# A token tower on one core: VectorE's order within a pipeline step turned

## The chip, the core and the metric

One of the eight cores of a Trainium2 chip runs the kernel. The metric is the device time of one execution in microseconds (us); the time given for a kernel is the median of its runs. The engines are TensorE (PE: matrix products and transposes into PSUM), VectorE (DVE), ScalarE (ACT: activations), GpSimd (POOL: elementwise work and gathers) and SyncE (SP: transfers). Each engine runs its own list of instructions in order, and the lists are tied together by semaphores.

## The reference, cut to what matters

16384 tokens (128 rows of 128) go through three blocks, each with 64 features. "norm" is the layer norm: subtract the mean, multiply by the reciprocal root of variance plus 1e-5.

```
item = emb[id];  geo = geo_table[id];  vis = visit_table[id]
h1 = item + 0.1 * mask * (norm(gelu([gelu(item Wi + bi), gelu(geo Wg + bg), gelu(vis Wv + bv)] Wf + bf)) * gamma + beta)
x2 = norm(h1)                                        # second norm
h2 = h1 + softmax(q k^T / 4) v  Wo + bo              # 4 heads of 16, within a row of 128 tokens
x3 = norm(h2)                                        # third norm
w  = x3 wr + br;  the 511 tokens of 1024 with the largest w are routed
out = h2 + x3 + (routed ? (gelu(x3 W1 + b1) W2 + b2) * w : 0)
```

In the program a row of 128 tokens takes the place of a batch entry in the attention and in the routing (the 63 largest of 128 are kept, `KEEP`).

## The kernel before, in words

The 128 rows are worked in 32 groups of 4 (`GB`), 128 tokens on the partitions and 4 x 64 features side by side. The order is written out by hand: `pipeline` calls a function `step(i, ...)` for each engine, 34 to 37 steps in all, of which steps 4 to 27 are a loop (two steps a turn) and the others are unrolled. In step i each engine works on five groups at once:

- a = i + 2: gather, the three embedding products, the first norm and the first residual (R<-s,u, line 709), then the second norm's statistics (st2);
- b = i + 1: the second norm's moments (mv2, ve2), its centred rows (c2) and scaled rows (x2), and the projections q, k and v;
- c = i: the scores and their maxima (line 612, four instructions, one a head);
- e = i - 1: the product of probabilities and values, its division (rsum, o), the output projection (line 774 on TensorE);
- d = i - 2: the attention residual (line 624: R + psum, signalled as h2), the third norm (st3, mv3, ve3, c3, x3), the routed layer and its sum Y (line 603), the routing weight W (line 716).

A norm goes over two engines: VectorE takes statistics (`stats`, line 507), moments (line 514, then ve at line 517) and centred rows (line 525); GpSimd takes the power -1/2 (`rstd`, line 313: rs2 from ve2 and so on); VectorE multiplies (`scale`, line 529). GpSimd also makes u (line 324), what is added to the first norm's rows.

What ties the step together around the change: TensorE may transpose the maxima (line 908) and project q and k into the banks of the scores (lines 915 and 920) only when all four maxima of the step are done. The item and geo product (line 871) uses the PSUM bank from which the residual reads, so it waits for h2 of group a - 4. The visit product (line 878) uses the bank from which Y is read. In step 30 (`NG - 2`) VectorE also runs four rounds of the top-k search (`rounds`, lines 557 and 558), behind the W sum, and in step 31 the rest of it; after that the routed sums and the stores follow.

Of the kernel before, what the change touches and what calls it, by code (L numbers as in the profile page):

```python
# [79 lines left out]
def build(nc, ids, table, packed, out):  # L80
    with ExitStack() as ctx:
# [107 lines left out]
        def wait(eng, name, per, g, k=None, alone=False):  # L189

            k = per if k is None else k
            if type(g) is int:
                if g < 0:
                    return
                if g >= NG:
                    g, k = NG - 1, per
            eng.wait_ge(S[name], g * per + k)  # L200
            if alone and type(g) is not int:
                eng.sem_inc(passed, 1)
# [8 lines left out]
        def on(g):  # L211

            return type(g) is not int or 0 <= g < NG

        def of(tile, g):

            return tile[:, bass.ds(g * GB, GB)]
# [15 lines left out]
        def late(i):  # L233

            return type(i) is int and i >= NG
# [21 lines left out]
        def wo_bank(e):  # L257
            return bank[3] if late(e + 1) else bank[6]
# [213 lines left out]
        def _(dve):  # L472
# [31 lines left out]
            def stats(src, st, done, g):  # L504

                for b in range(GB):
                    last = dve.bn_stats(st[:, b, :], src(b))  # L507
                last.then_inc(S[done], 1)

            def moments(st, mv, ve, st_done, mv_done, ve_done, g):  # L510

                wait(dve, st_done, 1, g, alone=True)
                for b in range(GB):
                    last = dve.bn_aggr(mv[:, b, :], st[:, b, :])  # L514
                last.then_inc(S[mv_done], 1)
                wait(dve, mv_done, 1, g)
                dve.tensor_scalar(ve[:, :], mv[:, :, 1], LN_EPS, None, ALU.add  # L517
                                  ).then_inc(S[ve_done], 1)
# [5 lines left out]
            def center(dst, src, mv, done):  # L524
                dve.tensor_tensor(dst[:, :, :], src, over_features(mv[:, :, 0]), ALU.subtract
                                  ).then_inc(S[done], 1)
# [59 lines left out]
            def add_routed(n):  # L586

                first, count = DVE_SUMS[n]
                part = slice(first, first + count)
                if n in ACT_SCALES:  # L590
                    dve.wait_ge(act_scaled, ACT_SCALES.index(n) + 1)
                else:
                    dve.tensor_tensor(Y[:, part, :], Y[:, part, :],
                                      coef[:, part].unsqueeze(2).to_broadcast([P, count, D]),
                                      ALU.mult).then_inc(scaled, 1)
                    dve.wait_ge(scaled, n + 1 - sum(m < n for m in ACT_SCALES))
                dve.tensor_tensor(R[:, part, :], R[:, part, :], Y[:, part, :], ALU.add
                                  ).then_inc(summed, 1)

            def ffn_out(d):  # L600
# [4 lines left out]
                    w["b2"].unsqueeze(1).to_broadcast([P, GB, D]), ALU.add  # L605
                ).then_inc(S["y_ready"], 1)

            def maxima(c, heads):

                for h in heads:  # L610
                    wait(dve, "s_ready", HEADS, c, h + 1)
                    dve.tensor_reduce(neg_max[:, GB * h:GB * h + GB],  # L612
                                      bank[h].rearrange("p (b k) -> p b k", b=GB),
                                      AX, ALU.max, negate=True).then_inc(S["max_ready"], 1)

            def step(i, odd, half):
                a, b, c, e, d = i + 2, i + 1, i, i - 1, i - 2
                if on(i + 3):
                    dve.tensor_copy(idx[1 - odd][:, :], of(idx_all, i + 3)
                                    ).then_inc(S["idx_ready"], 1)  # L620
                if on(d):

                    wait(dve, "wo_ready", 1, d)
                    dve.tensor_tensor(of(R, d), of(R, d),  # L624
                                      wo_bank(d)[:, 0:GB * D].rearrange("p (b d) -> p b d", b=GB),
                                      ALU.add).then_inc(S["h2_ready"], 1)
                if on(b):
                    moments(st2, mv2, ve2, "st2_ready", "mv2_ready", "ve2_ready", b)
                    center(c2, of(R, b), mv2, "c2_ready")
                if on(d):  # L630
                    wait(dve, "h2_ready", 1, d, alone=True)
                    stats(kept(d), st3, "st3_ready", d)
                if on(c):
                    maxima(c, (0,))
                if on(d):
                    moments(st3, mv3, ve3, "st3_ready", "mv3_ready", "ve3_ready", d)
                    center(c3, of(R, d), mv3, "c3_ready")
                if on(c):
                    maxima(c, (1,))
                if type(i) is int and i == NG - 2:  # L640
                    take_weights(0)
                if on(b):
# [2 lines left out]
                    ends(dve, "xt_ready", 1, b - 1)  # L645
                    wait(dve, "c2_ready", 1, b)
                    scale(x2, c2, rs2, "x2_ready")
                if on(c):
                    maxima(c, (2, 3))
                if late(i):  # L650
                    add_routed(1 if i == NG else 4)
                if on(d):
                    wait(dve, "rs3_ready", 1, d)
                    ends(dve, "r_ready", 1, d - 1)
                    ends(dve, "x3t_ready", 1, d - 1)
                    wait(dve, "c3_ready", 1, d)
                    scale(x3, c3, rs3, "x3_ready")
                if on(e):

                    pv = bank[5][:, :].rearrange("p (b h d) -> p b h d", b=GB, h=HEADS)  # L660
                    wait(dve, "pb_ready", 1, e)
                    dve.reciprocal(rsum[:, :, :], pv[:, :, :, HD]).then_inc(S["rsum_ready"], 1)
                    wait(dve, "rsum_ready", 1, e)
                    ends(dve, "ot_ready", 1, e - 1)
                    dve.tensor_tensor(
                        o[:, :, 0:D].rearrange("p b (h d) -> p b h d", h=HEADS), pv[:, :, :, 0:HD],
                        rsum[:, :, :].unsqueeze(3).to_broadcast([P, GB, HEADS, HD]), ALU.mult
                    ).then_inc(S["o_ready"], 1)
# [42 lines left out]
                if on(a):  # L711
                    wait(dve, "h1_ready", 1, a, alone=True)
                    stats(kept(a), st2, "st2_ready", a)
                if on(d):
                    wait(dve, "xw_ready", 1, d)
                    dve.tensor_reduce(of(W, d), xw[:, :, :], AX, ALU.add
                                      ).then_inc(S["w_ready"], 1)
# [32 lines left out]
        def _(pe):  # L750
# [80 lines left out]
            def step(i, odd, half):  # L831
# [41 lines left out]
                if on(a):  # L873

                    wait(pe, "vt_out", 1, a)
                    ends(pe, "y_ready", 1, a - 5)
                    for n in range(2):
                        last = mm(bank[7][:, n * P:(n + 1) * P],
                                  w["w_vi"][0:GB * VD, n * P:(n + 1) * P], vi_in[0:GB * VD, :],
                                  start=True, stop=True)  # L880
                    last.then_inc(S["vi_ready"], 1)
# [155 lines left out]
```

## Time and profile before

| what | value |
|---|---|
| median of 3 runs | 540.36 us (538.9 to 540.62) |
| profiled execution | 538.05 us, span 536.1 us |
| mean granted TensorE clock | 0.941 of full speed |
| busy: TensorE | 467.7 us (87%) |
| busy: VectorE | 436.1 us (81%) |
| busy: ScalarE | 373.8 us (70%) |
| busy: GpSimd | 344.4 us (64%) |

The span is the time from the first to the last instruction of the profiled execution. A busy share is an average over the whole span; which engine sets the end is read from the chain of waits, which is followed back from the last instruction. A row of the timeline has the start, the duration, the engine, the line and the tiles; in brackets stands how long the engine stood idle before it and what released it. Instructions of one engine may overlap by a little in the timeline, since the next starts while the last results are written.

### The profile page before, as it was taken

What the parts mean: (1) busy time and instruction counts of PE and PEld (TensorE: products, weight loads), DVE (VectorE), ACT (ScalarE), POOL (GpSimd) and SP (SyncE); (2) the same over time, 40 slices, a digit from 0 to 9 for tenths busy, and PEclk for the clock granted to TensorE, in tenths of its full rate; (3) what the DMA queues carried; (4) which work ended last, traced back from release to release, by engine and by line L of the source; (5) the groups of instructions that cost most, each with busy time, mean ns of one, the idle gap of its engine ahead of it and who ended that gap; (6) DMA issues with size and microseconds to landing.
All of it is one profiled execution on the core that took longest, in us unless ns stands there. A gap on an engine that the chain in (4) does not pass through costs nothing.

```text
span 536.1 us, 16134 instructions
## 1 busy us (share of the span) xinstructions
PE 467.7 (87%) x5636; PEld 362.9 (68%) x5636; DVE 436.1 (81%) x1657; ACT 373.8 (70%) x630; POOL 344.4 (64%) x410
## 2 busy tenths in 40 slices
PE   0678798999999999999999999999998999977753
PEld 0356577777777777777777777777776777755642
DVE  1257778788888898888888888888897889877787
ACT  0336577877777788888887777777787878743630
POOL 5477566676667777667777676676766777321664
PEclk9979899999999999999999999999999999986555
DMA  3112111111111111111111111111111112000344
GB/s 107 23 25 28 22 26 25 26 26 24 22 19 19 19 20 21 24 24 24 24 24 24 24 24 24 20 19 20 18 21 21 24 24 24 1 2 3 79 117 117
DMA packets 23716, 15.80 MB, mean 29 GB/s; under 512 B 18832, under 2 KB 21520, under 8 KB 23568
## 3 DMA queue, kind: packets, MB, share of 16 engines
q0 software_dynamic: 6144, 9.97, 13.2%
q1 hardware_dynamic: 17552, 5.58, 3.8%
q8 instruction: 11, 0.18, 0.1%
q14 instruction: 9, 0.07, 0.1%
HBM read 11.08 MB, written 4.19 MB: 28 GB/s over the span
## 4 chain that ended last, share of the span: by engine, by line
DVE 39%; PE 21%; issue 20%; POOL 11%; ACT 3%; DVEq 3%; DMA 2%; POOLq 0%; ACTq 0%
DVE st L507 7%; DVE neg_max L612 6%; POOL rs L313 6%; DVE mv L514 5%; DVE s L529 4%; PE psum L915 4%; POOL G L305 3%; DVE rm L704 2%; PE psum L920 2%; DVE R L709 2%; PE psum L927 2%; DVE x L529 2%; ACT prob L464 2%; PE psum L863 2%; PE psum L908 1%
## 5 line engine op out<-in xcount | busy, mean ns | idle before, releaser
L313 POOL TENSOR_TENSOR rs<-ve,minus_half 128x4 f32<-128x4 f32 x96 | 101.1, 1053 | 102.6 <-DVE ve L517 102.0
L305 POOL DMA_INDIRECT G<-table,idx x128 | 125.2, 978 | 40.3 <-issue 36.6
L612 DVE TENSOR_REDUCE neg_max<-psum 128x4 f32<-128x512 f32 x128 | 84.1, 679 | 3.1 <-PE psum L863 3.1
L784 PE MATMUL psum<-wt,hid 128*128 128x64 f32 x512 | 68.8, 291 | 2.0 <-ACT hid L457 2.0
L784 PEld LDWEIGHTS psum<-wt,hid 128*128 128x128 f32 x512 | 64.5, 205 | 5.9 <-ACT hid L457 2.4
L464 ACT ACTIVATE prob<-psum 128x512 f32<-128x512 f32 x128 | 66.1, 603 | 0.9 <-PE psum L826 0.6
L863 PE MATMUL psum<-k_s,q_s 32*128 32x128 f32 x1024 | 38.7, 288 | 10.9 <-ACT prob L464 10.8
L863 PEld LDWEIGHTS psum<-k_s,q_s 32*128 32x128 f32 x1024 | 32.9, 191 | 18.1 <-issue 12.2
L464 ACT ACT_TABLE_LOAD x32 | 41.1, 1283 | 5.9 <-PE psum L826 5.4
L457 ACT ACT_TABLE_LOAD x31 | 39.8, 1283 | 7.7 <-PE psum L951 7.2
L457 ACT ACTIVATE hid<-psum,wt 128x512 f32<-128x512 f32 x64 | 40.5, 683 | 5.4 <-PE psum L951 5.0
L672 DVE TENSOR_SCALAR k_s<-psum,wt 128x512 f32<-128x512 f32 x32 | 24.0, 751 | 24.6 <-PE psum L920 24.6
L507 DVE BATCH_NORM_STATS2 st<-R 128x6 f32 (+1 forms) x256 | 39.2, 216 | 5.3 <-DVE R L709 3.2
L871 PE MATMUL psum<-ig_in,wt 128*128 128x512 f32 x64 | 37.7, 673 | 6.2 <-DVE R L624 3.3
L951 PE MATMUL psum<-x3t,wt 64*128 64x256 f32 x256 | 39.0, 426 | 1.1 <-ACT x3t L451 0.5
L418 ACT ACT_TABLE_LOAD x30 | 38.5, 1283 | 0.5
L826 PE MATMUL psum<-q_s,k_s 32*128 32x128 f32 x1024 | 38.1, 285 | 0.7 <-DVE o_t L680 0.7
L430 ACT ACTIVATE fused<-psum,wt 128x256 f32<-128x256 f32 x32 | 15.2, 474 | 32.8 <-PE psum L892 32.8
L418 ACT ACTIVATE cat<-psum,wt 128x512 f32<-128x512 f32 x32 | 22.0, 687 | 22.0 <-PE psum L871 22.0
L808 PE MATMUL psum<-prob,V 128*32 128x128 f32 x1024 | 36.3, 285 | 0.0
L514 DVE BATCH_NORM_AGGREGATE mv<-st 128x2 f32<-128x6 f32 x384 | 35.4, 153 | 0.2
L826 PEld LDWEIGHTS psum<-q_s,k_s 32*128 32x128 f32 x1024 | 31.8, 187 | 5.2 <-DMA q_s<-max_t 0.8
(112 smaller groups left out, 1069.3 us busy)
## 6 DMA issues: line engine op xcount, KB each, us to landing
out<-R SPq DMA_DIRECT2D x11, 256.0 KB, 2.9
G<-table,idx POOLq DMA_INDIRECT x128
wt<-packed SPq DMA_DIRECT2D x1, 1028.0 KB, 5.1
out<-R SPq DMA_DIRECT2D x2, 512.0 KB, 4.1
q_s<-max_t SPq DMA_DIRECT2D x32, 8.0 KB
out<-R SPq DMA_DIRECT2D x2, 128.0 KB, 2.6
ids_sb<-ids SPq DMA_DIRECT2D x1, 64.0 KB, 1.9
```

What stands on the lines that cost most here:

```text
L305: pool.indirect_dma_start(G[par][:, b, :], None, table, bass.IndirectOffsetOnAxis(ap=idx[par][:, b:b + 1], axis=0),).then_inc(gathered[par ...
L313: pool.tensor_tensor(rs[:, :], ve[:, :], minus_half[:, :], ALU.pow).then_inc(S[dst], 1)
L418: act.activation(cat[:, :], bank[6][:, :], ACT.Gelu, bias=w["b_ig"]).then_inc(S["cat_ready"], 1)
L457: act.activation(by_row(hid[:, m, :]), two_banks((ffn_bank(d), ffn_bank(d) + 1), m), ACT.Gelu_apprx_tanh, bias=w["b_1"][:, m:m + 1]).then_ ...
L464: act.activation(prob[:, :, h, :], bank[h].rearrange("p (b q) -> p b q", b=GB), ACT.Exp, scale=SCALE).then_inc(S["prob_ready"], 1)
L507: last = dve.bn_stats(st[:, b, :], src(b))
L514: last = dve.bn_aggr(mv[:, b, :], st[:, b, :])
L612: dve.tensor_reduce(neg_max[:, GB * h:GB * h + GB], bank[h].rearrange("p (b k) -> p b k", b=GB), AX, ALU.max, negate=True).then_inc(S["max ...
L784: last = mm(bank[ffn_bank(d) + 1][:, s * D:(s + 1) * D], hid[:, m, slot(s)[0]], w["w_2"][:, m * D:(m + 1) * D], start=(m == 0), stop=(m == 1))
L826: last = mm(bank[h][:, tok], k_s[odd][rows, tok], q_s[odd][rows, tok], start=True, stop=True, tile_position=(ROW * h, 0))
L863: last = mm(bank[h][:, tok], q_s[odd][rows, tok], k_s[odd][rows, tok], start=True, stop=True, tile_position=(ROW * h, 0))
L951: mm(bank[ffn_bank(d) + r][:, m * 2 * P:(m + 1) * 2 * P], w["w_1"][rows, m * P:(m + 1) * P], x3t[rows, :], start=True, stop=True, tile_pos ...
```

## The change

On VectorE the attention residual of a group is added at the end of the step before (group e = i - 1 of step i instead of group d = i - 2 of the step after), behind the second norm's statistics of group a. Behind it come, in the same step, the second norm's moments and centred rows and the third norm's statistics, which stood at the next step's head. The third norm's moments and centred rows move ahead of the first maximum, its scaled rows (x3) from behind the last maxima to ahead of the third. For the last groups (`late`) the residual stays at the step's head. TensorE's visit product waits for Y by a wait of its own in the loop, since Y now comes behind the residual.

```diff
+            def residual(d):
+
+                wait(dve, "wo_ready", 1, d)
+                dve.tensor_tensor(of(R, d), of(R, d),
+                                  wo_bank(d)[:, 0:GB * D].rearrange("p (b d) -> p b d", b=GB),
+                                  ALU.add).then_inc(S["h2_ready"], 1)
...
-                if on(d):
-
-                    wait(dve, "wo_ready", 1, d)
-                    dve.tensor_tensor(of(R, d), of(R, d),
...
-                if on(b):
-                    moments(st2, mv2, ve2, "st2_ready", "mv2_ready", "ve2_ready", b)
-                    center(c2, of(R, b), mv2, "c2_ready")
-                if on(d):
+                if on(d) and late(i):
+                    residual(d)
                     wait(dve, "h2_ready", 1, d, alone=True)
                     stats(kept(d), st3, "st3_ready", d)
-                if on(c):
-                    maxima(c, (0,))
                 if on(d):
                     moments(st3, mv3, ve3, "st3_ready", "mv3_ready", "ve3_ready", d)
                     center(c3, of(R, d), mv3, "c3_ready")
+                if on(c):
+                    maxima(c, (0,))
                 if on(c):
                     maxima(c, (1,))
...
-                if on(c):
-                    maxima(c, (2, 3))
-                if late(i):
-                    add_routed(1 if i == NG else 4)
                 if on(d):
                     wait(dve, "rs3_ready", 1, d)
...
                     scale(x3, c3, rs3, "x3_ready")
+                if on(c):
+                    maxima(c, (2, 3))
+                if late(i):
+                    add_routed(1 if i == NG else 4)
...
                 if on(a):
                     wait(dve, "h1_ready", 1, a, alone=True)
                     stats(kept(a), st2, "st2_ready", a)
+                if on(e) and not late(i + 1):
+                    residual(e)
+                if on(a):
+                    moments(st2, mv2, ve2, "st2_ready", "mv2_ready", "ve2_ready", a)
+                    center(c2, of(R, a), mv2, "c2_ready")
+                if on(e) and not late(i + 1):
+                    wait(dve, "h2_ready", 1, e, alone=True)
+                    stats(kept(e), st3, "st3_ready", e)
                 if on(d):
                     wait(dve, "xw_ready", 1, d)
...
-                    ends(pe, "y_ready", 1, a - 5)
+                    wait(pe, "y_ready", 1, a - 5)
```

VectorE before the change, from a step's first residual R<-s1,u over the next step's head (a row is line, operation, written tile, read tiles, shape, count):

```order
L709 TENSOR_TENSOR R<-s1,u 128x256
L507 BN_STATS st2<-R 128x6 x4
L716 TENSOR_REDUCE W<-xw 128x4
L603 TENSOR_TENSOR Y<-psum,wt 128x256
L619 COPY idx0<-idx_all 128x4
L624 TENSOR_TENSOR R<-R,psum 128x256
L514 BN_AGGR mv2<-st2 128x2 x4
L517 TENSOR_SCALAR ve2<-mv2 128x4
L525 TENSOR_TENSOR c2<-R,mv2 128x256
L507 BN_STATS st3<-R 128x6 x4
L612 TENSOR_REDUCE neg_max<-psum 128x4
```

VectorE after the change, the same place:

```order
L708 TENSOR_TENSOR R<-s1,u 128x256
L507 BN_STATS st2<-R 128x6 x4
L611 TENSOR_TENSOR R<-R,psum 128x256
L514 BN_AGGR mv2<-st2 128x2 x4
L517 TENSOR_SCALAR ve2<-mv2 128x4
L525 TENSOR_TENSOR c2<-R,mv2 128x256
L507 BN_STATS st3<-R 128x6 x4
L723 TENSOR_REDUCE W<-xw 128x4
L603 TENSOR_TENSOR Y<-psum,wt 128x256
L626 COPY idx0<-idx_all 128x4
L514 BN_AGGR mv3<-st3 128x2 x4
```

The attention residual R<-R,psum, the moments, c2 and st3 have moved ahead of W, Y and the idx copy.

VectorE before the change, further on in the same step, around the maxima (neg_max):

```order
L525 TENSOR_TENSOR c3<-R,mv3 128x256
L612 TENSOR_REDUCE neg_max<-psum 128x4
L529 TENSOR_TENSOR x2<-c2,rs2 128x256
L612 TENSOR_REDUCE neg_max<-psum 128x4 x2
L529 TENSOR_TENSOR x3<-c3,rs3 128x256
L662 RECIPROCAL rsum<-psum 128x16
```

VectorE after the change, the same place:

```order
L525 TENSOR_TENSOR c3<-R,mv3 128x256
L619 TENSOR_REDUCE neg_max<-psum 128x4 x2
L529 TENSOR_TENSOR x2<-c2,rs2 128x256
L529 TENSOR_TENSOR x3<-c3,rs3 128x256
L619 TENSOR_REDUCE neg_max<-psum 128x4 x2
L661 RECIPROCAL rsum<-psum 128x16
```

Two maxima instead of one stand behind c3, and x3 stands ahead of the last two instead of behind them.

VectorE before the change, the end of step 30 (the rounds of the top-k search, of which there are four pairs):

```order
L716 TENSOR_REDUCE W<-xw 128x4
L557 MAX top<-wt_rank 112x8
L558 MATCH_REPLACE left<-top,wt_rank 112x128
...
L603 TENSOR_TENSOR Y<-psum,wt 128x256
L624 TENSOR_TENSOR R<-R,psum 128x256
L507 BN_STATS st3<-R 128x6 x4
L612 TENSOR_REDUCE neg_max<-psum 128x4
```

VectorE after the change, the same place:

```order
L611 TENSOR_TENSOR R<-R,psum 128x256
L507 BN_STATS st3<-R 128x6 x4
L723 TENSOR_REDUCE W<-xw 128x4
L557 MAX top<-wt_rank 112x8
L558 MATCH_REPLACE left<-top,wt_rank 112x128
...
L603 TENSOR_TENSOR Y<-psum,wt 128x256
L514 BN_AGGR mv3<-st3 128x2 x4
```

The residual of group 29 and its statistics stand ahead of W and the rounds instead of behind them.

## Rows read from the trace of the kernel before

**Rows 1.** The page, part 4: the chain that ended last, by engine.

```profile
DVE 39%; PE 21%; issue 20%; POOL 11%; ACT 3%; DVEq 3%; DMA 2%; POOLq 0%; ACTq 0%
```

**Rows 2.** The chain in order of time: start, duration, engine, written tile, line.

```profile
270.70 1.21 DVE neg_max L612 x2
...
273.94 0.24 PE psum L941 x2
...
274.32 0.63 DVE st L507 x4
```

**Rows 3.** Timeline of VectorE over one step of the loop.

```profile
264.39 0.43 DVE L709 TENSOR_TENSOR R<-s,u 128x256 f32 x1
...
265.51 0.42 DVE L716 TENSOR_REDUCE W<-xw 128x256 f32 x1
...
266.19 0.43 DVE L619 COPY idx<-idx_all 128x4 int32 x1
266.54 0.41 DVE L624 TENSOR_TENSOR R<-R,psum 128x256 f32 x1
...
267.27 0.17 DVE L517 TENSOR_SCALAR ve<-mv 128x4 f32<-128x4 f32 x1
267.42 0.43 DVE L525 TENSOR_TENSOR c<-R,mv 128x256 f32<-128x256 f32 x1
...
270.62 1.28 DVE L612 TENSOR_REDUCE neg_max<-psum 128x4 f32<-128x512 f32 x2
271.82 0.41 DVE L529 TENSOR_TENSOR x<-c,rs 128x256 f32<-128x256 f32 x1
...
273.42 0.75 DVE L672 TENSOR_SCALAR k_s<-psum,wt 128x512 f32<-128x512 f32 x1 [0.56 <-PE psum L920]
...
278.80 0.42 DVE L709 TENSOR_TENSOR R<-s,u 128x256 f32 x1
```

**Rows 4.** Timeline of GpSimd over the same step.

```profile
265.87 0.73 POOL L324 TENSOR_TENSOR u<-u,G 128x256 f32<-128x256 f32 x1 [0.18 <-POOL u L319]
...
269.62 1.01 POOL L313 TENSOR_TENSOR rs<-ve,minus_half 128x4 f32<-128x4 f32 x1 [0.89 <-DVE ve L517]
```

**Rows 5.** Timeline of VectorE in the unrolled start-up.

```profile
26.59 0.16 DVE L619 COPY idx<-idx_all 128x4 int32<-128x4 int32 x1
...
27.12 0.43 DVE L517 TENSOR_SCALAR ve<-mv 128x4 f32<-128x4 f32 x1
27.47 0.41 DVE L525 TENSOR_TENSOR c<-R,mv 128x256 f32<-128x256 f32 x1
```

**Rows 6.** Timeline of GpSimd in the start-up.

```profile
26.81 0.72 POOL L324 TENSOR_TENSOR u<-u,G 128x256 f32<-128x256 f32 x1
```

**Rows 7.** Timeline of TensorE over the step of rows 3.

```profile
267.09 1.10 PE L871 MATMUL psum<-ig_in,wt 128*128 128x512 f32 x2 [0.19 <-DVE R L624]
268.03 0.61 PE L878 MATMUL psum<-vi_in,wt 96*128 96x128 f32 x4
...
271.95 0.33 PE L908 MATMUL psum<-wt,neg_max 128*128 128x128 f32 x1 [0.16 <-DVE neg_max L612]
...
278.83 0.51 PE L774 MATMUL psum<-wo_part,o_t 65*128 65x64 bf16 x12
```

**Rows 8.** Timeline of VectorE at the end of step 30 and in step 31.

```profile
479.17 0.41 DVE L716 TENSOR_REDUCE W<-xw 128x4 f32<-128x256 f32 x1
...
482.05 0.28 DVE L558 MATCH_REPLACE8 left<-top,left 112x128 f32<-112x128 f32 x1
...
483.40 0.42 DVE L624 TENSOR_TENSOR R<-R,psum 128x256 f32<-128x256 f32 x1
...
486.43 0.69 DVE L612 TENSOR_REDUCE neg_max<-psum 128x4 f32<-128x512 f32 x1 [1.97 <-PE psum L863]
...
490.18 0.26 DVE L662 RECIPROCAL rsum<-psum 128x16 f32<-128x16 f32 x1
```

**Rows 9.** Timeline of TensorE at the same place.

```profile
482.72 0.65 PE L774 MATMUL psum<-wo_part,o_t 65*128 65x64 bf16 x12
```

More of the change, by code:

```diff
@@ L620, in step @@
                                     ).then_inc(S["idx_ready"], 1)
-                if on(d):
-                    wait(dve, "wo_ready", 1, d)
-                    dve.tensor_tensor(of(R, d), of(R, d),
-                                      wo_bank(d)[:, 0:GB * D].rearrange("p (b d) -> p b d", b=GB),
-                                      ALU.add).then_inc(S["h2_ready"], 1)
-                if on(b):
-                    moments(st2, mv2, ve2, "st2_ready", "mv2_ready", "ve2_ready", b)
-                    center(c2, of(R, b), mv2, "c2_ready")
-                if on(d):
+                if on(d) and late(i):
+                    residual(d)
                     wait(dve, "h2_ready", 1, d, alone=True)
                     stats(kept(d), st3, "st3_ready", d)
-                if on(c):
-                    maxima(c, (0,))
                 if on(d):
```

## The prediction, made before the changed kernel was run

> **What bounds the kernel now.** I read the chain by engine first, then the chain in order of time over one steady step, then the timeline of VectorE, GpSimd and TensorE over that step, and last the start and the end of the kernel, where a loop's pattern does not hold.
>
> The page's chain is a VectorE chain with a piece of TensorE in every step [rows 1]. In order of time it goes through the last two maxima on VectorE, then TensorE alone (transpose of the maxima, the query and key projections, small transposes, until 274.18 us), then back to VectorE at the first norm's statistics at 274.32 [rows 2]. So a step has two parts. From those statistics to the last maximum VectorE works one instruction after another on the chain (it also waits for one power on GpSimd). From the last maximum to those statistics TensorE works, and what VectorE does then is free: it stands 0.56 us idle before the key copy k_s [rows 3].
>
> I count time in a step from the start of the first norm's result, R<-s,u, at 264.39; the next one starts at 278.80, so a step takes 14.41 us [rows 3]. The loop has 24 such steps. In the old order the idx copy starts at 1.80, the residual at 2.15, ve2 at 2.88, c2 at 3.03, the third maximum at 6.23 and x3 at 7.43 [rows 3]. x3 stands in the free part: it starts as the last maximum (270.62 + 1.28 = 271.90) ends.
>
> **The change, part by part.** No instruction is added on VectorE; six groups are moved. Instructions overlap a little: behind the ve2 of the start-up, which ends at 27.12 + 0.43 = 27.55, the next starts at 27.47, so one costs its duration less 0.08 us [rows 5].
>
> *x3 ahead of the last two maxima.* It leaves the free part and enters the chain: 0.41 - 0.08 = +0.33 us a step [rows 3]. Is its rs3 there? In the old order the power for rs3 runs from 269.62 to 270.63, 6.24 after R [rows 4], and the moments that it waits for move about 0.7 us forward (the first maximum, 0.6, now comes behind them), so rs3 is there at about 5.5, and x3 wants it at about 6.1. No wait is added.
>
> *Residual, moments, rows and the third sums at the step's end.* They keep their lengths and stay on the chain; what changes is what GpSimd does beside them. From 1.48 to 2.21 GpSimd makes u [rows 4]. In the old order the idx copy lies on it: it starts at 266.19, lasts 0.43 and ends at 266.62, when u has just ended at 266.60; the residual comes 0.35 behind it [rows 3, 4]. A copy that meets no such instruction takes 0.16 [rows 5]. In the new order the residual takes the place of the W sum (1.12) and the idx copy goes behind Y, to about 3.7, where GpSimd makes only a power. It then costs 0.16 - 0.08, say 0.10, and the chain gains 0.25.
>
> But ve2 moves onto u. From the residual to ve2 it is 267.27 - 266.54 = 0.73, so ve2 comes at 1.85, with u still running to 2.21. The start-up shows this pair: there ve2 starts at 27.12 inside u (26.81 to 27.53), takes 0.43, ends 0.02 behind u, and c2 starts 0.06 ahead of u's end [rows 5, 6]. In the step c2 then starts at 2.15, not at 1.85 + 0.15 = 2.00 [rows 3]: +0.15. The residual itself, with one input in PSUM, reaches 1.54, over the start of u; nothing in the old step shows it held, since it starts there 0.06 before u ends. I take nothing for that, with 0.26 as the upper end, the stretch of ve2 (0.43 against 0.17).
>
> The rows thus show an instruction on VectorE ending with the one on GpSimd. The Trainium skill, SBUF — State Buffer, section "Who interferes with whom", states that VectorE copies and tensor_scalars in a two-port mode and a GpSimd instruction exclude one another for a whole instruction; the idx copy and ve2 of these rows agree. By that rule the hold is exchanged, not removed, as in the sum here; if only copies were held, ve2 would go free and a step would cost 0.15 less.
>
> A step: 0.33 - 0.25 + 0.15 = +0.23 us. Its ends: 0.33 - 0.35 = -0.02, about nothing, if the copy costs nothing and ve2 is not held; 0.33 + 0.26 = 0.59 if the copy gains nothing and ve2 loses its full stretch. Over 24 steps +5.5, from 0 to 14.2. The first steps behind the start-up wait for TensorE anyway, and I count nothing there.
>
> *h2 earlier for TensorE.* The item and geo product waits 0.19 us for the residual [rows 7]. That wait goes, since the residual now ends at about 1.5 and TensorE comes at 2.5. But the product of the visit features, which starts at 268.03, 3.64 after R [rows 7], now waits for Y, which now comes behind the residual, c2, the third sums and W, at about 3.34, and takes 0.42 as the W sum does [rows 3]: 3.76. So TensorE is late by about 0.15 and not early by 0.19. It had 0.16 in hand before the transpose of the maxima [rows 7], and the maxima come 0.23 later: hidden. Its bounds are -0.19 a step, -4.6 in all, if TensorE bounds the step, and +0.15 x 24 = 3.6.
>
> *The wait for the output projection.* The residual now asks for it 1.12 after R, not 2.15. The projection starts at 278.83 and takes 0.51, so it ends 0.54 after R [rows 7]: 0.58 in hand. Behind the residual all of VectorE would stand.
>
> *The end.* In step 30 no first norm is left, and the residual of group 29 now stands ahead of the W sum, four rounds of the top-k search and Y. The old order ran W at 479.17 and the rounds to 482.33 while TensorE made the projection, which ends at 482.72 + 0.65 = 483.37; the residual followed at 483.40 [rows 8, 9]. Now VectorE stands from 479.2 to 483.4, and W, the rounds and Y (about 3.6 us) come behind the residual and its 0.5 us of sums: Y at about 487.6, the third moments and c3 to 488.7, the first maximum at 488.7 instead of 486.43 [rows 8]. x3 waits for its power, some 1.5 us behind ve3, until 489.9; the last maximum ends at about 491.5, and rsum comes at 491.5 instead of 490.18 [rows 8]. VectorE leads from there, so +1.35, between 0 and the whole idle piece, 483.40 - 479.17 = 4.2. Step 30 also has x3 ahead of its last maxima, and steps 32 and 33 have it ahead of routed sums: up to 0.33 each, 1.0 in all; I take 0.6.
>
> **Sum.** 5.5 + 1.35 + 0.6 = +7.45 us. The profiled execution took 538.05 us (span 536.1 and 1.95 around it): 545.5. It lies 2.3 below the median of the three runs, 540.36, on which the result will stand, so 547.8.
>
> **Rivals.**
> *Faster: TensorE bounds the step, by the wait for h2.* It is the busiest engine of the page, and a wait of its own goes. At 0.19 x 24 = 4.6 the time is 535.8. It holds if TensorE reaches the transpose of the maxima after the last maximum; the row shows it there 0.16 early, and the wait for Y takes the gain back. Chance 0.12.
> *No change: the exchange of holds pays for x3.* If ve2 is not held and the rounds hide behind TensorE's scores, a step costs 0.33 - 0.25 = 0.08 at most, 1.9 in all, and with a free copy nothing: 540.4 to 542.3. For it: holds are set by who comes first, and u may be pushed back instead. Against it: the start-up pair. Chance 0.13.
> *Slower by TensorE: the wait for Y sets the step.* Once TensorE's delay is over 0.16 + 0.23 = 0.39, that is Y ending after 4.0, each further 0.1 a step costs 2.4 us; 0.2 over, 552.6. Y's end is forecast at 3.76. Chance 0.10.
> *The change does not do what it says*: the projection is later than the residual's new place, VectorE stands there, and h2 is no earlier. It needs 0.58 us of delay on a TensorE stretch that starts together with VectorE's. Beyond that, each 0.1 a step is 2.4 us; at 0.1 over, 550.2. Chance 0.05.
>
> **How the numbers follow.** The forecast has 0.60, the two slower rivals 0.15, the others 0.13 and 0.12. A measurement of this kernel tells about 0.3%, 1.6 us, from no change: under 538.7 is faster (0.12), over 542.0 slower (0.75), and 0.13 lies between. The forecast's own range is 542.5 to 554, from a step of +0.06 with half the end's cost up to +0.45 with twice that cost. The range that holds eight of ten goes from 540.0 to 554.5 and leaves out the faster case and the far end.
>
> **What would show it.** A step near 14.65 us. x3 between x2 and the third maximum; the third maximum at about 6.45 after R; k_s idle about 0.8 and not 0.56. The idx copy 0.16 long, ve2 0.3 to 0.45 long and ending with u. No wait of TensorE for the residual, a small one for Y, a larger one for the maxima. At the end an idle piece of 4 us on VectorE before the residual of group 29, and the rounds behind it. I am wrong if the third maximum starts at 6.2 or earlier after R, if TensorE no longer waits for the maxima, or if the step is shorter than 14.41.

## The result and the profile after

| | before | after |
|---|---|---|
| median (8 runs each) | 539.72 us (538.46 to 540.62) | 546.95 us (545.31 to 547.52) |
| profiled execution | 538.05 us, span 536.1 us | 547.12 us, span 545.2 us |
| mean granted TensorE clock | 0.941 | 0.951 |

The ratio is 1.013 with a 95% interval of 1.0112 to 1.0148: the change makes the kernel 7.2 us slower. The forecast was 547.8 us, with +7.45 for the change.

The page after the change, parts 1 and 4 (busy time and share of the span; the chain that ended last, by engine):

```profile
PE 472.9 (87%) x5636; PEld 361.5 (66%) x5636; DVE 437.5 (80%) x1657; ACT 376.2 (69%) x630; POOL 347.0 (64%) x410
...
DVE 36%; PE 30%; issue 16%; POOL 9%; ACT 4%; DMA 2%; DVEq 2%; POOLq 0%; ACTq 0%; SPq 0%
```

VectorE is busy 437.5 us against 436.1 before: almost nothing was added to its work, its order costs. In the chain TensorE's share has risen from 21 to 30% [rows 1]; the step shows why.

VectorE over one step of the loop after the change (start, duration, line, tiles; idle time before it and its releaser in brackets), to be read against [rows 3]:

```profile
269.08 0.42 DVE L708 TENSOR_TENSOR R<-s,u 128x256 f32 x1 [0.16 <-DVE s L529]
...
270.21 0.42 DVE L611 TENSOR_TENSOR R<-R,psum 128x256 f32 x1
270.55 0.37 DVE L514 BATCH_NORM_AGGREGATE mv<-st 128x2 f32<-128x6 f32 x4
270.95 0.36 DVE L517 TENSOR_SCALAR ve<-mv 128x4 f32<-128x4 f32 x1
271.23 0.41 DVE L525 TENSOR_TENSOR c<-R,mv 128x256 f32<-128x256 f32 x1
...
272.40 0.41 DVE L603 TENSOR_TENSOR Y<-psum,wt 128x256 f32 x1
272.74 0.15 DVE L626 COPY idx<-idx_all 128x4 int32 x1
272.80 0.36 DVE L514 BATCH_NORM_AGGREGATE mv<-st 128x2 f32<-128x6 f32 x4
...
274.89 0.75 DVE L529 TENSOR_TENSOR x<-c,rs 128x256 f32<-128x256 f32 x2
275.56 1.28 DVE L619 TENSOR_REDUCE neg_max<-psum 128x4 f32<-128x512 f32 x2
...
278.36 0.75 DVE L671 TENSOR_SCALAR k_s<-psum,wt 128x512 f32<-128x512 f32 x1 [0.87 <-PE psum L927]
...
283.73 0.42 DVE L708 TENSOR_TENSOR R<-s,u 128x256 f32 x1
```

The step takes 283.73 - 269.08 = 14.65 us and the one beside it 14.59, 14.62 in the mean; before they took 14.41 and 14.34, 14.375 in the mean. So a step is 0.245 longer. x3 stands in one pair with x2, ahead of the third maximum, which comes 6.48 after R<-s,u instead of 6.23. The idx copy takes 0.15. ve2 is stretched to 0.36 and ends at 271.31, as GpSimd's u does:

```profile
270.57 0.73 POOL L324 TENSOR_TENSOR u<-u,G 128x256 f32<-128x256 f32 x1 [0.18 <-POOL u L319]
```

TensorE in the same step, with its weight loads (PEld), to be read against [rows 7]:

```profile
271.54 1.12 PE L878 MATMUL psum<-ig_in,wt 128*128 128x512 f32 x2
272.87 0.71 PE L885 MATMUL psum<-vi_in,wt 96*128 96x128 f32 x4 [0.21 <-DVE Y L603]
273.51 1.08 PE L815 MATMUL psum<-prob,V 128*32 128x128 f32 x32
...
276.90 0.33 PE L915 MATMUL psum<-wt,neg_max 128*128 128x128 f32 x1 [0.16 <-DVE neg_max L619]
...
272.87 0.52 PEld L885 LDWEIGHTS psum<-vi_in,wt 96*128 96x128 f32 x4 [1.03 <-DVE Y L603]
```

The item and geo product no longer waits for the residual, and the visit product now waits for Y. The weight loader waits with it: all four weight loads stand behind Y. In the kernel before, the first of the four was already loaded while the product ahead of it ran:

```profile
267.60 0.19 PEld L878 LDWEIGHTS psum<-vi_in,wt 96*128 96x128 f32 x1 [0.24 <-issue]
268.03 0.42 PEld L878 LDWEIGHTS psum<-vi_in,wt 96*128 96x128 f32 x3 [0.24 <-issue]
```

So the visit product takes 0.71 instead of 0.61. What follows it starts 273.51 - 269.08 = 4.43 after R, and started 4.18 after R before (268.57, the product of probabilities and values, less 264.39). TensorE is 0.25 later at that point, just as much as VectorE is at the third maximum, and its wait for the maxima is 0.16 as it was. In the step beside this one the rows show no such wait, neither before nor after the change. But there the chain has changed its way: before it ran through the last maxima in both steps (285.03, then the transpose at 286.28), after the change it leaves VectorE at Y and stays on TensorE up to the transpose and beyond (the chain in order of time):

```profile
287.05 0.42 DVE Y L603
...
287.61 0.68 PE psum L885 x4
...
291.46 0.33 PE psum L915
```

The last maximum ends at 290.13 + 1.28 = 291.41 in that step, 0.05 ahead of the transpose, so the two engines are level there and bound the loop together; in the step shown first VectorE does.

The end of step 30 and step 31 on VectorE, against [rows 8]:

```profile
489.96 0.42 DVE L611 TENSOR_TENSOR R<-R,psum 128x256 f32<-128x256 f32 x1 [4.02 <-PE psum L781]
...
490.94 0.40 DVE L723 TENSOR_REDUCE W<-xw 128x4 f32<-128x256 f32 x1
...
494.17 0.42 DVE L603 TENSOR_TENSOR Y<-psum,wt 128x256 f32<-128x256 f32 x1
...
495.32 1.28 DVE L619 TENSOR_REDUCE neg_max<-psum 128x4 f32<-128x512 f32 x2
...
505.69 0.28 DVE L582 COPY coef<-psum 128x112 f32<-128x112 f32 x1 [0.54 <-PE psum L808]
...
513.59 0.42 DVE L529 TENSOR_TENSOR x<-c,rs 128x256 f32<-128x256 f32 x1 [0.91 <-POOL rs L313]
```

The idle piece of 4 us stands ahead of the residual of group 29, with W, the rounds and Y behind it. From the last R<-s,u (473.33; before 466.33) to the coefficient copy 32.36 us pass, before 31.30 (497.63 - 466.33): +1.06. From the copy to the end of the span 39.5 pass, before 38.5: +1.0. There x3 stands ahead of the routed sums and waits 0.91 for its power, in step 32 as in step 33.

The two profiled spans differ by 9.1. From 106.23 (after: 108.11), the seventh R<-s,u, to the last but one, the loop takes 346.12 and 351.25: +5.1. The end behind it takes +2.1 (83.75 and 85.84). The other 1.9 lie in the start-up ahead of 106.23 and are none of the change's: the order of e6 below is the same up to there, and its profile reaches that R at 106.38. Repeats of one kernel lie up to 2 us apart (545.31 to 547.52 above), so where only a part of the kernel is in question its piece of the trace is compared and not the median.

### The profile page after: what moved, and what is told of

Read it like the earlier page. It is cut to its first block, busy times and chain, and to the rows that moved or that the text cites. A ratio compares the mean times of both kernels' runs of the same rounds, so it can differ in the third digit from the quotient of the medians.

```text
span 545.2 us, 16160 instructions
## 1 busy us (share of the span) xinstructions
PE 472.9 (87%) x5636; PEld 361.5 (66%) x5636; DVE 437.5 (80%) x1657; ACT 376.2 (69%) x630; POOL 347.0 (64%) x410
## 4 chain that ended last, share of the span: by engine, by line
DVE 36%; PE 30%; issue 16%; POOL 9%; ACT 4%; DMA 2%; DVEq 2%; POOLq 0%; ACTq 0%; SPq 0%
DVE st L507 7%; POOL rs L313 5%; DVE mv L514 4%; DVE neg_max L619 4%; DVE s L529 4%; PE psum L922 4%; PE psum L899 3%; PE psum L815 3%; DVE rm L703 2%; PE psum L927 2%; PE psum L897 2%; DVE R L708 2%; PE psum L934 2%; PE psum L885 2%; POOL G L305 2%
## 5 line engine op out<-in xcount | busy, mean ns | idle before, releaser
L619 DVE TENSOR_REDUCE neg_max<-psum 128x4 f32<-128x512 f32 x128 | 81.9, 681 | 0.9 <-PE psum L870 0.9
L507 DVE BATCH_NORM_STATS2 st<-R 128x6 f32 (+1 forms) x256 | 40.3, 214 | 4.2 <-issue 0.3
L418 ACT ACT_TABLE_LOAD x30 | 38.5, 1283 | 0.5
L885 PEld LDWEIGHTS psum<-vi_in,wt 96*128 96x128 f32 x128 | 18.3, 199 | 30.2 <-issue 16.3
L425 ACT ACTIVATE pv_t<-psum 128x512 f32<-128x512 f32 x32 | 19.1, 597 | 27.0 <-PE psum L815 27.0
```

The lines of the kernel that those rows point to most:

```text
L418: act.activation(cat[:, :], bank[6][:, :], ACT.Gelu, bias=w["b_ig"]).then_inc(S["cat_ready"], 1)
L619: dve.tensor_reduce(neg_max[:, GB * h:GB * h + GB], bank[h].rearrange("p (b k) -> p b k", b=GB), AX, ALU.max, negate=True).then_inc(S["max ...
```

## Experiments

Each is told against the kernel it was made from, "before" or "after". A step is the mean of the two steps of a turn of the loop, which differ by 0.04 to 0.2 us.

| kernel | step, us | median, us | ratio to before, 95% |
|---|---|---|---|
| before | 14.375 | 539.26 to 539.73 | 1 |
| after | 14.62 | 546.95 | 1.0112 to 1.0148 |
| e1: after, x3 back in the loop | 14.455 | 542.36 | 1.0004 to 1.0062 |
| e2: before, x3 ahead | 14.77 | 550.57 | 1.0137 to 1.0232 |
| e3: before, idx copy behind st3 | 14.205 | 536.10 | 0.9885 to 0.9944 |
| e4: after, W between residual and mv2 | 14.53 | 545.80 | 1.0071 to 1.0126 |
| e5: after, old end of step 30 | 14.62 | 546.88 | 1.0102 to 1.0153 |
| e6: after, x3 back in steps 32, 33 | 14.62 | 544.93 | 1.0076 to 1.0122 |
| e7: after, W and Y ahead of the residual | 14.715 | 549.41 | 1.016 to 1.0209 |
| e8: e3, mv3 and c3 ahead of the first maximum | 14.385 | 540.79 | 0.9999 to 1.0039 |
| e9: after, Y ahead of the residual | 14.52 | 544.26 | 1.0051 to 1.0116 |
| e10: e9, x3 back | 14.185 | 536.63 | 0.9907 to 0.9951 |
| e11: e4, x3 back | 14.31 | 539.23 | 0.9955 to 1.0007 |
| e12: e10, old end of step 30 | 14.18 | 534.88 | 0.9892 to 0.995 |

**x3's place, in both orders (e1, e2).** In e1 the last maxima of the loop stand ahead of x3 again:

```diff
+                if on(c):
+                    maxima(c, (2, 3))
                 if on(d):
...
                     scale(x3, c3, rs3, "x3_ready")
-                if on(c):
-                    maxima(c, (2, 3))
```

> The changed kernel with x3 put back behind the last two maxima in steps up to 31; the residual, moments and sums stay at the step's end. Theory 1, VectorE's chain alone sets the step: x3 gives back its 0.33 us in each of 24 steps, 7.9, and some 0.3 in steps 30 and 31: about 539. Theory 2, TensorE has become late too, since its visit product waits for Y: after the change it reaches the transpose of the maxima only 0.05 to 0.16 us ahead of the last maximum, so no more than that comes back, 24 x 0.1 = 2.5: about 544.5.

x3 gave back 0.165 a step, half of its 0.33 and more than theory 2's 0.1; the median lies between the two theories. TensorE waits for Y and no longer for the maxima:

```profile
257.37 0.68 PE L885 MATMUL psum<-vi_in,wt 96*128 96x128 f32 x4 [0.20 <-DVE Y L603]
...
261.04 0.27 PE L915 MATMUL psum<-wt,neg_max 128*128 128x128 f32 x1
```

With x3 off the chain TensorE holds the step. e2 does the reverse, x3 alone moved ahead in the kernel before:

> The kernel before with only x3 moved ahead of the last two maxima (steps up to 31). Theory 1, x3 enters VectorE's chain: +0.33 a step, +7.9, and up to 0.15 a step more, since rs3 comes at 6.24 us after R and x3 would now want it at 6.23: 547.6 to 551. Theory 2, the step is held elsewhere (by the residual's new place and Y) and x3 is hidden: 540.

It costs 0.395 a step, and TensorE waits 0.47 to 0.56 for the maxima: here x3 stands wholly on the chain. The surplus over 0.33 fits the pair x2, x3, which takes 0.81 there and 0.75 in the changed kernel; that x3 meets its power a little early, since the moments were not moved forward in e2, was not tested by itself.

**The idx copy alone (e3).** In the kernel before, the copy goes from ahead of the residual to behind the third statistics:

```diff
-                if on(i + 3):
-                    dve.tensor_copy(idx[1 - odd][:, :], of(idx_all, i + 3)
-                                    ).then_inc(S["idx_ready"], 1)
...
                     stats(kept(d), st3, "st3_ready", d)
+                if on(i + 3):
+                    dve.tensor_copy(idx[1 - odd][:, :], of(idx_all, i + 3)
+                                    ).then_inc(S["idx_ready"], 1)
```

> The kernel before with only the idx copy moved, from the step's head to behind the third norm's sums, where GpSimd makes no u. Theory 1, the copy is held until u ends and stands on the chain: it costs 0.10 and not 0.35 us, 0.25 x 24 = 6.0 back: about 533.7. Theory 2, the same, but TensorE has only its 0.16 us in hand: 3.8 back, about 536. Rival, the 0.35 us are the copy's own cost: no change, 539.7.

```profile
252.63 0.15 DVE L631 COPY idx<-idx_all 128x4 int32 x1
```

The copy takes 0.15, and the first maximum starts 0.06 behind its start. A step is 0.17 shorter; of the forecast 0.25 that is two thirds. The missing third lies on VectorE: the third maximum comes only 0.18 earlier in one step of the loop and 0.15 in the other (5.97 and 6.07 after R, before 6.15 and 6.22), and the steps follow it (0.175 and 0.165). The 0.35 was read in one of two steps that take turns. In the other the copy stood only 0.26 on the chain (280.69 to 280.95 before the change). In the step of the 0.35 the residual now starts 0.44 behind Y and not 0.33 as in the other. The median met theory 2's 536, but the reason that theory 2 gave, TensorE, is not what the rows show. This one moved line makes the kernel before 0.85% faster.

**ve2 under u (e4).** The W sum goes from behind st3 to between the residual and mv2, so that ve2 comes behind u:

> The changed kernel with the W sum moved between the residual and the second moments, so that ve2 comes 0.33 us later, after u has ended. Theory 1, ve2 is held by u and W fills the hold: 0.13 us a step, 3.1 in all: about 543.8, and ve2 at 0.17 us. Rival, the longer ve2 (0.26 to 0.36 us) is not a hold: no change, 547. If W is pushed onto u and stretched itself, also no change.

```profile
273.80 0.17 DVE L517 TENSOR_SCALAR ve<-mv 128x4 f32<-128x4 f32 x1
...
275.05 0.17 DVE L626 COPY idx<-idx_all 128x4 int32 x1
275.21 0.38 DVE L514 BATCH_NORM_AGGREGATE mv<-st 128x2 f32<-128x6 f32 x4
```

In e4 ve2 takes 0.17, and a step is 0.09 shorter, not 0.13 to 0.15: the hold is real. ve2 had been stretched by 0.10 in one of the two steps and by 0.19 in the other. The first comes back (0.09). In the second only 0.10 does, since mv3 there starts 0.16 behind the copy (the rows above), after the change 0.06.

**The end (e5, e6).** e5 puts the residual of group 29 back to the head of step 31; e6 puts x3 behind the routed sums in steps 32 and 33. The edit of e5:

```diff
-                if on(d) and late(i):
+                if on(d) and late(i + 1):
                     residual(d)
...
-                if on(e) and not late(i + 1):
+                if on(e) and not late(i + 2):
                     residual(e)
```

> The changed kernel with only the residual and third sums of group 29 put back to the head of step 31, behind W, the four rounds and Y of step 30. Theory 1, the rounds lie in TensorE's projection again: the idle 4 us before the residual go, rsum of step 31 comes 0.9 to 1.3 us earlier behind the last R<-s,u: about 546. Rival, the first maximum waits for TensorE's scores anyway and the rounds cost nothing behind the residual: 547.

> The changed kernel with x3 put back behind the routed sums in steps 32 and 33 only. Theory 1, VectorE stands 0.91 us before x3 in each of them until the power is there, and a routed sum filled that time: 1.0 us back in all, about 546, and no idle time of VectorE before x3 there. Rival, x3 behind the routed sums delays what follows it by as much: 547.

The medians of six runs don't tell these apart from repeats, so the pieces of the trace are read. The rows of e5, the last R<-s,u, the residual and the coefficient copy:

```profile
474.36 0.42 DVE L708 TENSOR_TENSOR R<-s,u 128x256 f32<-128x256 f32 x1
...
491.05 0.41 DVE L611 TENSOR_TENSOR R<-R,psum 128x256 f32<-128x256 f32 x1
...
493.82 1.29 DVE L619 TENSOR_REDUCE neg_max<-psum 128x4 f32<-128x512 f32 x2 [0.78 <-PE psum L870]
...
504.40 0.28 DVE L582 COPY coef<-psum 128x112 f32<-128x112 f32 x1 [0.54 <-PE psum L808]
```

From R to the copy 30.04 pass: 2.3 less than in the changed kernel and 1.26 less than before. So the rounds behind the residual cost 2.3, and the third moments, which now fill part of the 1.97 us that VectorE stood idle ahead of the first maximum of step 31 [rows 8] (0.78 are left), give back 1.26. The forecast of +1.35 was the sum of both and came out at +1.06. In e6 from the copy (504.88) to the end 38.5 pass as before, 1.0 less than after: that is x3's price in steps 32 and 33. Ahead of the copy e6 is 0.5 longer than after the change, where TensorE makes the first maximum of step 30 wait for 0.76 instead of 0.35, and the step ahead of its last R<-s,u is 0.3 longer (14.28, after the change 13.97), so its whole end is only 0.2 shorter. The two kernels have the same order in both places; what made them differ there is not known.

**Why Y may not simply go first (e7 to e9).** e7 moves W and Y ahead of the residual in the loop, to free ve2 and the visit product together:

> The changed kernel with W and Y of the loop's steps put back ahead of the residual; the moments and third sums stay at the step's end, x3 stays ahead of the last maxima, step 30 as changed. Then ve2 comes after u, and TensorE need not wait for Y. Theory 1, VectorE's chain: 0.13 us a step back as in the run with W alone, 14.53 to 14.47 a step: 543 to 544.5. Theory 2, TensorE's wait for Y was a bound of its own beside x3: more than that, 14.35 or less: under 541. If TensorE now waits for the residual (h2) instead: 547.

Every theory missed: a step is 0.095 longer than after the change, though ve2 takes 0.17 and the visit product waits for nothing. TensorE waits 0.54 to 0.66 for the maxima. The loss is in VectorE's own list, from the third statistics on (e7):

```profile
259.33 0.60 DVE L507 BATCH_NORM_STATS2 st<-R 128x6 f32 x4
259.84 0.15 DVE L626 COPY idx<-idx_all 128x4 int32 x1
260.07 0.38 DVE L514 BATCH_NORM_AGGREGATE mv<-st 128x2 f32<-128x6 f32 x4
```

With W and Y gone only the idx copy stands between the statistics and the moments made from them. mv3 starts 0.14 behind the end of st3 (259.93) and 0.23 behind the start of the copy; after the change, with W and Y in between, it starts 0.06 behind the copy's start. The groups of the moments over 200 to 390 us of the trace show the same as idle time of VectorE ahead of them (the last column; busy time and mean ns of one stand before it). First after the change, then e7:

```profile
L514 DVE BATCH_NORM_AGGREGATE mv<-st 128x2 f32<-128x6 f32 x157 | 14.5, 153 | 0.0
```

```profile
L514 DVE BATCH_NORM_AGGREGATE mv<-st 128x2 f32<-128x6 f32 x152 | 14.2, 156 | 0.9
```

These are 13 steps: 0.07 idle in each, and the overlap of 0.08 with the instruction before is lost as well. The same gap is not particular to statistics: st2, too, starts 0.15 behind the end of the R<-s,u that it reads (269.50 to 269.65 after the change). In the kernel before the first maximum keeps statistics and moments apart. e8 is e3 with mv3 and c3 ahead of the first maximum. It was made for another question, the step with the late gather (see "The loop" below), but it also brings mv3 close to st3:

> The kernel before with the idx copy behind the third sums, as in the run with the copy alone, and the third moments and rows ahead of the first maximum. One gather late in the run is issued 2.07 us later than the others, and the step that meets it took 15.83 us before and 15.16 after the change, where the third power and with it the gathers come earlier. Theory: the steps stay at 14.20 and this one falls by 0.5 to 0.9: about 535.4. Rival, the longer step has another reason: 536.1.

Theory and rival missed, with 535.4 and 536.1 forecast and 540.79 measured. The steps did not stay at 14.20, and the step with the late gather fell by 0.13 (15.65 in e3, 15.52), not by 0.5 to 0.9. e8 loses 0.18 a step against e3, and its group of moments has the same idle time as e7's:

```profile
L514 DVE BATCH_NORM_AGGREGATE mv<-st 128x2 f32<-128x6 f32 x156 | 14.6, 156 | 1.0
```

e9 keeps W behind the statistics and moves only Y:

```diff
+                if on(d) and not (type(i) is int and i >= NG - 2):
+                    ffn_out(d)
                 if on(e) and not late(i + 1):
                     residual(e)
...
-                if on(d) and not late(i):
+                if on(d) and type(i) is int and NG - 2 <= i < NG:
                     ffn_out(d)
```

> The changed kernel with one move: in the loop Y stands ahead of the residual, W stays behind the third statistics, so the order is R, st2, Y, residual, mv2, ve2, c2, st3, W, idx, mv3. Theory A (the two costs of the new place are ve2's hold by u and the wait of the visit product for Y; e7 was slower only because mv3 stood right behind st3 and waited for it): ve2 0.15 to 0.18 long, no wait of TensorE for Y, idx to mv3 0.06 as in the changed kernel, a step 14.45 to 14.55, median 543.5 to 545.5. Theory B (e7 was slower because the residual, pushed onto u, or Y ahead of it, costs by itself): a step 14.65 to 14.75, median 547.5 to 549.5, although idx to mv3 is 0.06 again.

Theory A holds, with a remainder. One step of e9 on VectorE (ve2, the copy, the moments), then TensorE's visit product and transpose of the maxima:

```profile
255.02 0.17 DVE L517 TENSOR_SCALAR ve<-mv 128x4 f32<-128x4 f32 x1
...
256.27 0.16 DVE L626 COPY idx<-idx_all 128x4 int32 x1
256.34 0.37 DVE L514 BATCH_NORM_AGGREGATE mv<-st 128x2 f32<-128x6 f32 x4
...
256.25 0.61 PE L887 MATMUL psum<-vi_in,wt 96*128 96x128 f32 x4
...
260.36 0.33 PE L917 MATMUL psum<-wt,neg_max 128*128 128x128 f32 x1 [0.34 <-DVE neg_max L619]
```

A step is 0.10 shorter than after the change, and TensorE waits for the maxima again, 0.34 in this step and 0.55 in the other. In that other step mv3 follows the copy only after 0.18 to 0.19, without idle time, much as in e4; after the change both steps have 0.06. That about 0.1 of one step in two is not explained.

**All of the change but x3 and Y (e10 to e12).** e10 is e9 with x3 behind the last two maxima in every step, e11 the same on e4, e12 is e10 with the end of e5.

> As e9, and x3 back behind the last two maxima in every step (behind the routed sums in steps 32 and 33): the kernel before with residual, moments, rows and third sums turned, but without the three things that cost (x3 on the chain, ve2 on u, Y behind the residual). Theory A: a step 14.15 to 14.25, the step with the late gather about 15.0, median 535 to 537.5, as the kernel before with the idx copy behind st3 (e3), less what the earlier power rs3 gives back once. Theory B: TensorE holds the step as in e1: 14.4 to 14.5, median 540 to 542.5.

> As e4 (W between residual and second moments, Y behind st3), and x3 back behind the last two maxima in every step. Theory 2 (TensorE, late by its visit weights that wait for Y, holds the step once VectorE is short): a step 14.35 to 14.45, median 538.5 to 541, with a wait of TensorE for Y and none for the maxima. Theory 1 (VectorE's own list sets the step): 14.53 - 0.33 = 14.20, median 535.5 to 537.5, with TensorE waiting for the maxima.

e10 stands at 14.185, 0.335 below e9: x3's place is worth 0.335 a step when nothing else holds the step. It is 0.19 below the kernel before. That is hardly the turned order's own gain: e3, with nothing but the idx copy off u, has 0.17 of it. The step with the late gather takes 15.35 in e10, not the forecast 15.0. Of the two steps that take turns e11 keeps one at e10's 14.22 and has the other at 14.40 (14.14 in e10), without a wait of TensorE for the maxima in either: with Y late TensorE holds that second step. e11's median lies in theory 2's range, its mean step of 14.31 between the two theories.

> As e10, and the residual of group 29 with its sums back at the head of step 31, behind W, the rounds and Y. If the rounds behind that residual are what the end still costs in e10 (the first coefficient copy comes 32.23 after the last R<-s,u there, 31.30 in the kernel before and 30.04 in e5): the copy at 30.0 to 31.3 after that R, no idle piece of 4 us, steps as in e10 (14.14 and 14.22), median 534.5 to 536. If the end is set elsewhere: the copy at 32.2 again and the median 536 to 537.5, as e10. Read by the trace first, since 1 to 2 us in the median are near what repeats of one kernel differ by.

The copy comes 30.29 after R in e12 (494.23 - 463.94) against 32.23 in e10, in the range of the first theory. The rest behind the copy is 1.0 shorter too (37.5 against 38.5), which was not expected. The rows show where: TensorE's sixteen products for the next Y take 2.94 there and 3.67 in e10, and VectorE no longer waits 0.83 for them. TensorE's granted clock is 0.79 of full speed in the 2 us behind the copy, 0.50 in e10: it fell to the lower of its two levels, 1.2 GHz, later. Ahead of the coefficients' transpose TensorE had stood idle for 3.65 in e12 and for 1.99 in e10. But e5, with the same end of step 30 and the same idle 3.65, has 0.50 behind the copy and takes 3.67, so this 1.0 is not shown to be the order's doing. e12 and e3 are both about 0.8% faster than the kernel before; their intervals overlap.

## Why the prediction was right, and where it was not

**The step, +0.23 forecast, +0.245 measured.** Three runs take it apart: from before to e10 -0.19 (the turned order, above all the idx copy off u), from e10 to e9 +0.335 (x3), from e9 to after +0.10 (ve2 on u and Y late; e4, which frees ve2 alone, has 0.09 of it). The forecast's terms were -0.25, +0.33 and +0.15. x3 was sized right for VectorE's chain; put back in the changed kernel (e1) it returns only 0.165, since TensorE holds the rest. The other two were 0.05 to 0.06 too large each, with opposite signs. Both had been worked out for one of the two steps that take turns, the one with the longer holds: the copy stood 0.35 on the chain there and 0.26 in the other step, and ve2 is stretched by 0.19 there and by 0.10 in the other. That the errors cancel is luck. The exchange of holds is what the rows show: the idx copy at 0.15, ve2 at 0.27 to 0.36 with its end at u's, and at 0.17 behind u in e4. That agrees with the rule of the Trainium skill that the prediction weighed (SBUF — State Buffer, "Who interferes with whom"), under which ve2 is held for the rest of GpSimd's instruction. Not every instruction of GpSimd holds a copy, though: the idx copy of e3 takes 0.15 (252.63) while a power runs on GpSimd (252.06 to 253.09).

**TensorE and Y: the step that failed.** The visit product was forecast to start 3.76 after R and started at 3.79. But the delay was taken as 0.15 and hidden, with a larger wait of TensorE for the maxima as its sign. It is 0.25, because the weight loads wait for Y with the product, which takes 0.71 and not 0.61; no larger wait is there. That 0.25 used up all the cover that x3's place had given. It didn't change the sum, since VectorE's 0.25 and TensorE's 0.25 run side by side, but it makes the late Y a second bound: with x3 back and ve2 free (e11) a step is still 0.125 longer than in e10, where Y is early; in e1, where ve2 is on u as well, it is 0.27 longer. The sign that was listed as proving the forecast wrong, that TensorE no longer waits for the maxima, was badly chosen: every other step shows no such wait after the change, but none before it either. What did change in that step is the chain, which now runs through Y and the visit product.

**The loop.** 24 steps at 0.245 are 5.9, and the loop took 5.1 more. The difference lies in one step, which the prediction did not look at: in both kernels one gather near 400 us is issued after 2.07 us and not after 0.30. The row before the change, then after:

```profile
403.25 0.95 POOL L305 DMA_INDIRECT G<-table,idx  x1 [2.07 <-issue]
```

```profile
409.51 0.96 POOL L305 DMA_INDIRECT G<-table,idx  x1 [2.07 <-issue]
```

Behind it GpSimd's power for the first norm is late and VectorE waits for it, before for 1.81, after for 0.90:

```profile
408.00 0.53 DVE L704 TENSOR_TENSOR rm<-rs,valid 128x4 f32<-128x4 f32 x1 [1.81 <-POOL rs L313]
```

```profile
414.27 0.57 DVE L703 TENSOR_TENSOR rm<-rs,valid 128x4 f32<-128x4 f32 x1 [0.90 <-POOL rs L313]
```

In the changed order the gathers of a step start 5.75 after R (274.83), before 6.42 (270.81), so the power that follows them, and rm, come as much earlier. That step took 15.16 instead of 15.83, shorter by 0.67 where the others grew by 0.245. In eleven of the fourteen kernels this step lasts 9.5 from the start of its first gather. e8, e10 and e12 take 0.3 to 0.4 more, and the rows of e8 and e10 show where: rm is stretched to 1.19 (0.57 after the change) and ends at 406.81 in e10, 0.03 behind GpSimd's sum of R and x (406.06 to 406.78).

```profile
405.62 1.19 DVE L703 TENSOR_TENSOR rm<-rs,valid 128x4 f32<-128x4 f32 x1 [1.22 <-POOL rs L313]
```

So the gain that e8 and e10 expected from earlier gathers was mostly lost again.

**The projection's wait and the end.** The residual starts 1.13 after R without a wait, so the rival that it finds no projection is out. The end cost 2.1 of the forecast 1.95: 1.06 instead of 1.35 for the rounds, 1.0 instead of 0.6 for x3, since x3 there does not only take its place ahead of other work but waits for its power. Here, too, errors of opposite sign cancel: the sum of the forecast is closer than its terms.

**What stays open.** What sets the length of the start-up from run to run, why one gather is issued late, why mv3 follows the copy late in one of two steps of e4 and e9, and why TensorE's clock falls later at the end of e12.

## What to carry to other kernels

Follow a moved instruction to what other engines load ahead: a product that must wait for a bank takes its weight loads along, and the delay is longer than the wait. Keep other work between statistics and the moments made from them; a reordering that brings the two side by side can lose more than it frees. Work with slack belongs behind the last instruction that another engine waits for: x3 ahead of the last maxima cost 0.335 a step where nothing else held the step, more than the 0.245 that the whole change lost, and the same turned order without it and with Y early is faster than the kernel before, nearly all of it by the one copy that no longer meets GpSimd's u. Where the steps of a loop take turns, read a hold in both before it is multiplied by their number.

## What the runs showed of the hardware that was not expected

- Moments with only the idx copy between them and their statistics start 0.14 to 0.15 behind the end of these (259.93 to 260.07 in e7, 256.17 to 256.32 in e8) and leave VectorE 0.07 idle in a step; with W, Y or a maximum in between no idle time is shown.
- Weight loads of TensorE that run under the product ahead when nothing holds them (267.60, 268.03 before) all stand behind the wait when the product has one of its own (272.87 after): 0.71 instead of 0.61 for four products.
- One gather out of 128, the same one in all fourteen profiles, is issued late: after 2.07 us instead of 0.30 (1.92 in e2).
- A small two-input product on VectorE, rm (128x4), takes 1.19 when it comes under two elementwise instructions of GpSimd (405.62 in e10, 409.92 in e8) and 0.48 to 0.57 in the steps shown otherwise.
